# Forward transforms of a Fourier operator: modes copied on 128 partitions and moved by 16 transfers per group

### What does this kernel compute?

```python
def _fourier_layer(v, W1, W2):
    B, C, Sx, Sy = v.shape                      # 32, 32, 64, 64
    x_ft = jnp.fft.rfft2(v)
    out1 = jnp.einsum('bixy,ioxy->boxy', x_ft[:, :, :M1, :M2], W1)      # M1 = M2 = 12
    out2 = jnp.einsum('bixy,ioxy->boxy', x_ft[:, :, -M1:, :M2], W2)
    ...
    return jnp.fft.irfft2(out_ft, s=(Sx, Sy))
...
for i in range(L):                              # L = 4
    x1 = _fourier_layer(v, W1, W2)
    x2 = jnp.einsum('bcxy,cd->bdxy', v, w_w[i]) + w_b[i][None, :, None, None]
    v = x1 + x2
    # batch norm over (B, Sx, Sy), then relu in all layers but the last
```

### What does the change do?

In the three later forward transforms VectorE alone copies the modes, in three copies of 128 partitions per group, to a buffer `XT`, which shares its place with `T1`. The sync engine then starts 16 transfers per group, one for each image, half and component, that bring 32 partitions of 1,152 bytes each to their partitions in `XS`. `XS` is laid out with the image outermost, so that what a transfer writes is one run per partition; the mix reads it with a stride, and the copies of the lifted layer write one run. A group's first `T1` copy waits for the transfers of the group before it; the mix waits for all of them.

```diff
@@ -29,6 +29,7 @@
 MROW = 64 + HK
 BN_EPS = 1e-5
 HALVES = (slice(0, P // 2), slice(P // 2, P))
+MODES = KY * KX
 QUARTERS = tuple(slice(P // 4 * k, P // 4 * (k + 1)) for k in range(4))
 
 
@@ -93,7 +94,7 @@
 
 
     V = sb("V", [P, NQ, XY])
-    XS = sb("XS", [P, KY, KX // 2, 2, B])
+    XS = sb("XS", [P, B, KY, KX // 2, 2])
     W = sb("W", [P, KY, KX // 2, C])
     stage = sb("stage", [P, NQ * KY // 2 * MROW])
     fy = sb("fy", [P, 4 * KY])
@@ -114,8 +115,9 @@
     VB = [stage[:, 512 * k:512 * (k + 1)].rearrange("p (t n) -> p t n", n=P) for k in range(3)]
     Y1 = stage[:, 1536:1536 + 1536].rearrange("p (k n) -> p k n", n=P)
     T1 = stage[:, 3072:3072 + 1536].rearrange("p (k n) -> p k n", n=P)
+    XT = stage[:, 3072:3072 + 4 * MODES].rearrange("p (u n) -> p u n", u=4)
     O = stage[:].rearrange("p (q k m) -> p q k m", q=NQ, k=KY // 2)
-    xs_flat = XS[:].rearrange("p k x s b -> p (k x s b)")
+    xs_flat = XS[:].rearrange("p b k x s -> p (b k x s)")
     T2 = xs_flat[0:MROW, 0:768].rearrange("p (k n) -> p k n", n=P)
     G2 = xs_flat[0:MROW, 768:768 + 4096].rearrange("p (s j n) -> p s j n", j=4, n=P)
     G = xs_flat[:, 4864:4864 + 32 * MROW].rearrange("p (x m) -> p x m", m=MROW)
@@ -135,7 +137,7 @@
     s_tr = sem("fno_v_turned"); s_vb = sem("fno_vb_ready")
     s_f1 = sem("fno_f1"); s_y1 = sem("fno_y1_ready")
     s_t1p = sem("fno_y1_turned"); s_t1 = sem("fno_t1_ready")
-    s_f2 = sem("fno_f2"); s_xa = sem("fno_xs_by_act"); s_xd = sem("fno_xs_by_dve")
+    s_f2 = sem("fno_f2"); s_xa = sem("fno_xs_by_act"); s_xd = sem("fno_xs_by_dve"); s_xs = sem("fno_xs_written")
     s_mix = sem("fno_mixed"); s_oa = sem("fno_o_by_act"); s_od = sem("fno_o_by_dve")
     s_t2p = sem("fno_o_turned"); s_t2 = sem("fno_t2_ready")
     s_gp = sem("fno_gp"); s_g = sem("fno_g_ready")
@@ -198,6 +200,9 @@
             layer_weights(l + 1)
             sp.wait_ge(s_sum, NQ * NSUB * (l + 1))
             conv_weights(l + 1)
+            for q in range(NQ):
+                sp.wait_ge(s_xd, 8 * NQ + 3 * (NQ * l + q + 1))
+                write_modes(sp, q)
         for j in range(NQ // 4):
             for r in range(2):
                 sp.wait_ge(s_qv, NSUB // 2 * j + 2 * (r + 1))
@@ -245,8 +250,7 @@
             if g == 0:
                 pe.wait_ge(s_y1, NSUB // 2 * (n0 + q + 1))
                 if not first:
-                    pe.wait_ge(s_xa, (n0 + q + NQ - 1) * 8)
-                    pe.wait_ge(s_xd, (n0 + q + NQ - 1) * 8)
+                    pe.wait_ge(s_xd, 8 * NQ + 3 * (n0 + q - 1))
             for j in range(4):
                 mm = pe.transpose(ps[:, 5 + g, P * j:P * (j + 1)], Y1[:, 4 * g + j, :], ident[:])
             mm.then_inc(s_t1p, 1)
@@ -280,12 +284,29 @@
     def xs_parts():
         return [(b, h, c) for b in range(QB) for h in range(2) for c in range(2)]
 
-    def xs_copy(op, q, b, h, c, bank=5):
+    def slot(q, b):
+
+        return QB * q + (b ^ 2 * (q % 2))
+
+    def lift_copy(op, q, b, h, c, bank):
 
         src = ps[C * b:C * (b + 1), bank:bank + 3, 0:384].rearrange("p g (k m) -> p g k m", k=4)[:, :, :, 48 * c + 24 * h:48 * c + 24 * h + 24]
         r = 64 * h + 32 * c
-        dst = XS[r:r + 32].rearrange("p (g k) x s b -> p g k (x s) b", g=3)[:, :, :, :, QB * q + (b ^ 2 * (q % 2))]
-        return op(dst, src)
+        return op(XS[r:r + C, slot(q, b)].rearrange("p (g k) x s -> p g k (x s)", g=3), src)
+
+    def xt_copy(op, g):
+
+        dst = XT.rearrange("p u (k m) -> p k u m", k=KY)[:, 4 * g:4 * g + 4]
+        return op(dst, ps[:, 5 + g, 0:384].rearrange("p (k u m) -> p k u m", k=4, u=4))
+
+    def write_modes(sp, q):
+
+        for b, h, c in xs_parts():
+            r = 64 * h + 32 * c
+            dst = XS[r:r + C, slot(q, b)].rearrange("p k x s -> p (k x s)")
+            sp.dma_start(dst, XT[C * b:C * (b + 1), 2 * c + h]).then_inc(s_xs, 16)
+
+    WRITES = 16 * 4 * QB
 
     def act_copy(dst, src):
         return nc.scalar.activation(dst, src, ACT.Copy)
@@ -301,18 +322,11 @@
                 act.wait_ge(s_t1p, (n0 + u // 4) * 3)
             src = ps[:, 3 + u % 2, 0:384].rearrange("p (t k m) -> p t k m", t=8, k=KY)
             nc.scalar.activation(y1_view(u % 4), src, ACT.Copy).then_inc(s_y1, 1)
-        def xs(q, part):
-            act.wait_ge(s_f2, n0 + q + 1)
-            for b, h, c in xs_parts()[:8][part]:
-                xs_copy(act_copy, q, b, h, c).then_inc(s_xa, 1)
         for t in range(-4, NSUB * (nq + 1) + 3):
             if not first and t + 4 < NSUB * nq:
                 ready(t + 4)
             if t >= 3 and t % 2 == 1 and (t - 3) // 2 < nq * NSUB // 2:
                 y1((t - 3) // 2)
-            q, s = divmod(t - 2 * NSUB, NSUB)
-            if not first and q >= 0 and s < 3:
-                xs(q, slice(3 * s, 3 * s + 3))
 
     def dve_forward(dve, n0, nq, first):
         def vb(t):
@@ -324,12 +338,11 @@
         def t1(q, g):
             dve.wait_ge(s_t1p, (n0 + q) * 3 + g + 1)
             if g == 0 and q:
-                dve.wait_ge(s_f2, n0 + q)
+                dve.wait_ge(s_xs, WRITES * (n0 + q - 1))
             nc.vector.tensor_copy(T1[:, 4 * g:4 * g + 4, :].rearrange("p k n -> p (k n)"), ps[:, 5 + g, :]).then_inc(s_t1, 1)
-        def xs(q, part):
+        def xs(q, g):
             dve.wait_ge(s_f2, n0 + q + 1)
-            for b, h, c in xs_parts()[8:][part]:
-                xs_copy(nc.vector.tensor_copy, q, b, h, c).then_inc(s_xd, 1)
+            xt_copy(nc.vector.tensor_copy, g).then_inc(s_xd, 1)
         for t in range(NSUB * (nq + 1) + 3):
             if t < NSUB * nq:
                 vb(t)
@@ -338,7 +351,7 @@
                 t1(q, s - 4)
             q, s = divmod(t - 2 * NSUB, NSUB)
             if not first and q >= 0 and s < 3:
-                xs(q, slice(3 * s, 3 * s + 3))
+                xs(q, s)
 
 
 
@@ -368,7 +381,7 @@
         for q in range(NQ):
             act.wait_ge(s_xr, q + 1)
             for b, h, c in xs_parts()[:8]:
-                xs_copy(act_copy, q, b, h, c, 5 * (q % 2)).then_inc(s_xa, 1)
+                lift_copy(act_copy, q, b, h, c, 5 * (q % 2)).then_inc(s_xa, 1)
         act.wait_ge(s_lift, 1)
         act_copy(Y1[:, 0, :], ps[:, 3, 0:P]).then_inc(s_liftc, 1)
         act.wait_ge(s_lift, 2)
@@ -381,7 +394,7 @@
         for q in range(NQ):
             dve.wait_ge(s_xr, q + 1)
             for b, h, c in xs_parts()[8:]:
-                xs_copy(nc.vector.tensor_copy, q, b, h, c, 5 * (q % 2)).then_inc(s_xd, 1)
+                lift_copy(nc.vector.tensor_copy, q, b, h, c, 5 * (q % 2)).then_inc(s_xd, 1)
 
 
 
@@ -389,8 +402,10 @@
 
 
         pe.wait_ge(s_w, 16 * m + 16)
-        pe.wait_ge(s_xa, 8 * NQ * (m + 1))
-        pe.wait_ge(s_xd, 8 * NQ * (m + 1))
+        pe.wait_ge(s_xa, 8 * NQ)
+        pe.wait_ge(s_xd, 8 * NQ)
+        if m:
+            pe.wait_ge(s_xs, WRITES * NQ * m)
         keep_clock(pe, 0, 1)
         for k in range(KY):
             for g in range(2):
@@ -398,9 +413,9 @@
                     pe.wait_ge(s_od if g else s_oa, m * OCOPIES + 4 * (k - 1))
                 for j in range(6 * g, 6 * g + 6):
                     for h in range(2):
-                        mm = pe.matmul(ps[0:C, 4 * (k % 2) + 2 * g + h, 64 * (j % 6):64 * (j % 6) + 64],
-                                       W[64 * h:64 * h + 64, k, j, :],
-                                       XS[64 * h:64 * h + 64, k, j].rearrange("p s b -> p (s b)"), start=True, stop=True)
+                        out = ps[0:C, 4 * (k % 2) + 2 * g + h, 64 * (j % 6):64 * (j % 6) + 64]
+                        mm = pe.matmul(out.rearrange("p (s b) -> p s b", s=2), W[64 * h:64 * h + 64, k, j, :],
+                                       XS[64 * h:64 * h + 64, :, k, j, :].rearrange("p b s -> p s b"), start=True, stop=True)
                 mm.then_inc(s_mix, 1)
 
     def o_copy(op, k, g, b):
```

### What does the profiler show before the change?

One profiled execution on the slowest core, in us unless ns is written; L12 is line 12 of the kernel. 1 busy time (PEld: TensorE's weight loads), 2 busy tenths in 40 slices (PEclk: granted clock), 3 DMA queues, 4 the chain that ended last, 5 costly groups with the idle time before them and its releaser, 6 DMA issues. The chain is left out here.

```text
span 2755.1 us, 63319 instructions
## 1 busy us (share of the span) xinstructions
PE 2078.3 (75%) x28163; PEld 1608.2 (58%) x28163; DVE 1543.9 (56%) x3270; ACT 1066.1 (39%) x1874; POOL 138.5 (5%) x83
## 2 busy tenths in 40 slices
PE   5499778987799778938884767775777777735997
PEld 3366656666566656517673645554666666624775
DVE  7456666666666666633236455445566666654444
ACT  6445755467546665412221332322222222211332
POOL 7000000000000000010001000001000000013000
PEclk8789888998899899966666888997888788865999
DMA  3200000000000000030000000000000000000001
GB/s 131 78 6 3 3 2 36 1 4 2 36 2 3 2 2 2 1 65 1 1 1 1 1 1 1 1 1 1 2 2 2 2 2 2 2 1 1 1 1 23
DMA packets 20794, 29.59 MB, mean 11 GB/s; under 512 B 16773, under 2 KB 18822, under 8 KB 19401
## 3 DMA queue, kind: packets, MB, share of 16 engines
q1 hardware_dynamic: 20524, 25.55, 3.3%
HBM read 23.45 MB, written 2.10 MB: 9 GB/s over the span
## 5 line engine op out<-in xcount | busy, mean ns | idle before, releaser
L575 ACT ACTIVATE fno_V<-ps,fno_wb_col 128x512 f32<-128x512 f32 x256 | 164.3, 687 | 210.5 <-DVE fno_XS L523 210.5
L523 DVE BATCH_NORM_STATS2 fno_XS<-ps 128x6 f32<-128x512 f32 x256 | 165.8, 690 | 131.8 <-PE ps L475 131.8
L323 DVE COPY fno_stage<-ps 128x512 f32<-128x512 f32 x200 | 137.8, 691 | 135.3 <-PE ps L230 130.5
L291 ACT ACTIVATE fno_XS<-ps 32x288 f32<-32x288 f32 x256 | 171.3, 669 | 44.8 <-PE ps L258 36.3
L288 DVE COPY fno_XS<-ps 32x288 f32<-32x288 f32 x256 | 171.6, 670 | 28.0 <-PE ps L258 17.9
L475 PEld LDWEIGHTS ps<-fno_iy,fno_XS 48*128 48x128 f32 x2048 | 124.2, 187 | 104.0 <-issue 104.0
L297 ACT ACTIVATE fno_V<-fno_V,fno_agg 128x512 f32<-128x512 f32 x192 | 148.3, 807 | 4.1 <-DVE fno_agg L559 2.6
L475 PE MATMUL ps<-fno_iy,fno_XS 48*128 48x128 f32 x2048 | 148.7, 285 | 0.0
L472 PE MATMUL ps<-fno_V,fno_conv 64*64 64x512 f32 x1024 | 139.7, 615 | 0.7
L230 PE MATMUL ps<-fno_ident,fno_V 128*128 128x128 f32 x768 | 135.2, 305 | 0.0
L241 PE MATMUL ps<-fno_fy,fno_stage 128*32 128x48 f32 x6400 | 118.0, 219 | 13.4 <-DVE fno_stage L323 7.2
(11 more groups left out here) (370 smaller groups left out, 4316.2 us busy)
## 6 DMA issues: line engine op xcount, KB each, us to landing
fno_W<-in_modes SPq DMA_DIRECT2D x4, 2304.0 KB, 9.0
fno_V<-in_zero SPq DMA_DIRECT2D x2, 2800.0 KB
out<-H SPq DMA_DIRECT2D x6, 256.0 KB, 4.6
H<-in_txt SPq DMA_DIRECT2D x4, 256.0 KB, 5.3
fno_V<-in_zero SPq DMA_DIRECT2D x2, 400.0 KB
fno_V<-in_grid SPq DMA_DIRECT2D x2, 336.0 KB
fno_XS<-in_x SPq DMA_DIRECT2D x1, 512.0 KB
fno_V<-in_lifts SPq DMA_DIRECT2D x1, 512.0 KB
```

The costliest lines, as they stand in the source:

```text
L291: return nc.scalar.activation(dst, src, ACT.Copy)
L323: nc.vector.tensor_copy(VB[t % 3].rearrange("p t n -> p (t n)"), ps[:, t % 3, :]).then_inc(s_vb, 1)
L523: nc.vector.bn_stats(stats[:, unit(p, s, e), :], ps[:, 4 + 2 * (s % 2) + e, :]).then_inc(s_st, 1)
L575: act.activation(V[:, 2 * p + e, 512 * s:512 * (s + 1)], ps[:, 4 + 2 * (s % 2) + e, :], ACT.Identity, bias=wb_col[:]).then_inc(s_vw, 1)
```

### What were the times without the change?

| | |
|---|---|
| time, median of 3 runs | 2745.26 us (2734.62 to 2755.87) |
| the profiled execution | 2757.23 us, its span 2755.1 us |
| busy: PE, DVE, ACT | 2078.3 us (75%), 1543.9 us (56%), 1066.1 us (39%) |
| granted TensorE clock, mean | 0.834 of full speed |
| DMA | 29.59 MB, mean 11 GB/s |

### What was predicted before the run?

It took the ring of shared buffers, closed by `T1` waiting for transfers, as the bound: 20.0 against 18.0 us a group, 21 waits +42 us, tails +15, sum +57, less overlaps +40: 2785 us, 8 in 10 between 2715 and 2840.

### Did it help?

New time over old: 1.0539, so slower.

| | before | after |
|---|---|---|
| time, median of 4 runs each | 2747.51 us (2734.62 to 2755.87) | 2896.18 us (2888.33 to 2898.05) |
| ratio after / before | | 1.0539, 95% interval 1.0507 to 1.0571 |
| span of the profiled execution | 2755.1 us | 2893.2 us |
| busy: PE, DVE, ACT | 2078.3, 1543.9, 1066.1 us | 2127.1, 1425.5, 919.3 us |

The change makes the kernel 5.4% slower, though VectorE has 118 us and ScalarE 147 us less to do. From the page of the changed kernel: the slices, then the costliest groups of the lines that changed, then the DMA issues.

A forecast was written before the change was run, and what follows sets the result against it.

The forecast's parts named there:

- The wait per group, from the last `XT` copy to the first `T1` copy: Later forward transforms: 16 issues take 7.5 us, the nearest landing 1.8 us, so 9.3 us until `T1` is released.
- The sum: One group's period in the later forward transforms: 19.3 us, about 20.0 with TensorE's lower clock, against 18.0 today.
- The landing: Arrival of a group's transfers in `XS`: 1.8 us, added to the 7.5 us for 16 issues.
- The clock: TensorE after the idle stretch in each group: its lower clock adds about 0.7 us, an estimate.
- The tail, from the last along_x to the mix: End of each later forward transform: 2 us of copies and 9.3 us of transfers, +5 us, three times +15 us.
- The strided reads of the mix: The mix's reads of `XS` in its new layout: counted as free.
- Less some for waits that overlap: Whole kernel: waits that overlap bring the sum of +57 us down to +40 us.
- first `T1` copy to along_x: Within a group's period: three `T1` copies with two `VB` copies between them, 3.4 us.
- end of along_x to the last `XT` copy: Within a group's period: the next turn 0.7 us, then three `VB` and three `XT` copies, 3.7 us.
- the lifted layer's gain: First layer: copies get contiguous outputs, but the inverse transform waits for the zero rows' DMA until 139.36 us; nothing counted.

### Why was the prediction right in direction and wrong in size?

2785 us was predicted, 2715 to 2840 as the range; it became 2896. That the kernel gets slower, and by which wait, was right. The main cause is the one that was named: the buffer `XT` lies on `T1`, so each group's first `T1` copy waits until the 16 transfers of the group before have been issued and have landed, and VectorE, which works in order, stands still meanwhile (220 us in all). It is shown by a kernel with the same copies and transfers, but `XT` in its own place: 2746.4 us, 150 us below the changed kernel. It is level with the one before by a balance: its groups follow each other every 15.5 us instead of 18.3, 58 us less over 21 periods, while its tails (last product with `fx` to the mix) cost 34 us and its strided mixes 24 us more. The engine time that the change took away (147 us from ScalarE, 118 from VectorE) didn't show in the time, since VectorE alone now waits longer than it was relieved by.

The steps that failed are sizes, and one cost that was put at nothing:

- **The wait per group, from the last `XT` copy to the first `T1` copy: 9.3 us predicted, 12.3 us measured in the median.** The sum took 0.47 us per issue, from transfers of 32 partitions with 16 bytes each, and 7.5 us for 16. A transfer of 32 partitions with 1,152 bytes holds its engine for 0.59 us in the median, with some up to 1.7, and 16 take 10.7 us. The landing was right: 1.8 us predicted and 1.9 measured, both from the start of an issue; 1.3 us of it come after the last issue has ended. So the predicted waits were 3.0 us too short in each of 21 periods and 2.1 us in each of three tails, some 69 us, the largest miss. With half of the issues given to a second engine the wait was 7.5 us and the kernel took 2767.0 us, so the issuing, not the data, is what made the wait long. The Trainium skill, "DMA: Bandwidth & Descriptors", section "Issuing engines are not separate DMA queues", says that starting DMAs on several engines saves only the time to initiate them, which is usually small beside the DMA. That it saves only this agrees with the trace: the issuing fell by 4.6 us and the wait by 4.8. That it is small doesn't hold here: it is 10.7 of 12.3 us.
- **The clock: 0.7 us a group predicted, 1.9 us measured** at along_x, the products with `fx` that end a group, alone (4.11 us at the granted clock of 0.50, 2.20 at 1.00). TensorE had been busy for 1 us of the 9 before. When unread matmuls filled that stretch and the gap behind it, along_x went back to 2.20 us and the kernel to 2863.4 us, 33 us less. A first try that left 2.1 us and then 1.25 us unfilled gave only 10 us: the clock then fell a little later.
- **The tail, from the last along_x to the mix: +5 us each predicted, +9.3 us measured.** The mix waits for the last group's transfers in the same way: 11.4 us from the last copy until TensorE goes on, not 9.3. The rest is the clock: along_x took 3.5 to 4.1 us instead of 2.20, and the unread matmuls just ahead of the mix 2.0 us, at a granted clock of 0.50, instead of 1.1.
- **The strided reads of the mix, counted as free: +24 us.** The mix grew from 22.9 to 31.9 us in each of four layers, and three of them show (behind the first, TensorE still waits 16 us for the transfer of the zero rows). There was some slack in the kernel before, where the mix waited for ScalarE's copies of its results, 0.5 us in each 2.04 (the row below the list). But with the stride 48 such matmuls take 2.66 us, more than the slack holds. With the reads made contiguous, the matmuls went from 283 back to 216 ns and the mix to 24.0 us. The Trainium skill, "SBUF — State Buffer", in the section "Door 1", says that SBUF has 16-byte lines and that accesses in a new line each pay a penalty. By that rule, reads 1,152 bytes apart are slower, and the trace agrees with its 283 ns against 216.
- **"Less some for waits that overlap"** took 17 us off the sum with no row behind it. What was gained outside the periods, tails and mixes is 11 us, at places where no group waits for its transfers.

A step of the mix in the kernel before, with its slack in brackets:

```profile
437.97 1.53 PE L401 MATMUL ps<-fno_XS,fno_W 64*32 64x64 f32 x48 [0.51 <-ACT fno_stage L291]
```

Right were the order of the waits in a period and the other terms of its sum: first `T1` copy to along_x 3.4 us predicted and 3.1 measured, end of along_x to the last `XT` copy 4.4 and 4.1; and that the lifted layer's gain is mostly hidden (the first inverse transform starts 4.6 us earlier). The three measured parts, 97 us in the periods, 28 in the tails, 24 in the mixes, less 11 us elsewhere, make the 138 us between the two profiled spans.

The prediction did not see that the change holds a gain, in the layout. Alone, with the 16 copies kept as they were, it made the kernel 1% faster, 2719.6 us (ratio 0.9898, 0.9860 to 0.9936): the copies had taken 0.67 us when they wrote single elements 128 bytes apart, and take 0.40 (ScalarE) and 0.46 us (VectorE) when they write one run, which pays for the dearer mix and more. That is also 27 us below the kernel with `XT` apart, so the transfers, even from a place of their own, cost more than copies that write one run.

### What carries over to other kernels?

Before copies are turned into transfers, work out the transfers' issuing time on the engine that starts them, with issues of the same partitions and bytes; here 16 of them held an engine for 10.7 us, ahead of the landing. If their source shares its place with a buffer of the next step, that whole time stands between one step and the next: the engines relieved by the change only wait, and here TensorE's clock fell as well. And when a copy is long for its size, look at its strides first: a layout that makes the writes one run may be worth more than moving the work.

### What did the runs show of the hardware that was not expected?

- One issue of a transfer of 32 partitions x 1,152 bytes, SBUF to SBUF, held the sync engine for 507 ns at least, 591 in the median, 1680 at most, and ScalarE's queue for 514, 622 and 1950 ns in the kernel that split them. Eight at a time on each of the two took 5.8 and 6.1 us in the median, where half of the sixteen on the sync engine alone is 5.4 us, so the two hindered each other little.
- A matmul of 64 columns whose moving operand lies 1,152 bytes apart: 576 of them took 31.9 us, 55 ns each; with neighbours at most 24.0 us, 42 ns, paced by the copies behind them.
- A 32x288 copy out of PSUM took 0.67 us on either engine when it wrote elements 128 bytes apart, 0.40 us on ScalarE and 0.46 us on VectorE when it wrote one run.
- A stall filled for all but its last 2.1 us left the granted clock at 1.00 up to the next along_x, in the middle of which it fell: a fill that ended early gave 10 us, one that went on up to along_x gave 33.
